# Delta rule on eight cores: the triangle inverses doubled in 32x32 blocks on four row groups, with the last doubling as one corner product per block

### What is the reference?

```python
strict = jnp.tril(jnp.ones((C, C), bool), -1)
A0 = -jnp.where(strict, jnp.einsum('bnid,bnjd->bnij', wk, wk) * L[:, None], 0.0)
A = jnp.linalg.inv(eye - A0)                   # unit lower triangle, 64x64, per head and chunk
intra = jnp.where(strict, jnp.einsum('bnid,bnjd->bnij', rk, wk) * L[:, None], 0.0)

def step(S, inp):                              # scanned over the chunks
    A_i, v_i, wk_i, rkg_i, wkg_i, intra_i = inp
    v_corr = A_i @ v_i
    wk_corr = A_i @ wk_i
    v_new = v_corr - wk_corr @ S
    o_i = rkg_i @ S + intra_i @ v_new
    S = gamma_C * S + wkg_i @ v_new
    return (S, o_i)
```

### Which lines change?

Levels 1 to 4 of the doubling now treat the four 32x32 diagonal blocks of a tile apart: A, AT and the masked matrices are kept as 128 partitions x 4 heads x 32 columns, and each product is 32x32x32, one at each of four row groups (16 products a call in place of 8). A second set of gram matrices is made for these blocks. The last doubling (32 to 64) becomes two products of 32x32 for each 64-block, that give its corner; ScalarE copies between them and puts the blocks and the corner together in a full inverse, whose other parts are set to zero once. The masks for blocks are copied at the start of the stage.

```diff
--- before.py
+++ after.py
@@ -1980,7 +1980,12 @@
     with Stage(nc, "drr") as R:
         four = lambda name: [R.sb(f"{name}{n}", [P, H, HALF]) for n in range(GROUP)]
         wkm = [R.sb(f"wkm{n}", [P, H, P]) for n in range(GROUP)]
-        nx, nxt, mt, A, AT, ma = (four(n) for n in ("nx", "nxt", "mt", "A", "AT", "ma"))
+        Q, BLOCKS = P // 4, 4
+        quarters = lambda name: [R.sb(f"{name}{n}", [P, H, Q]) for n in range(GROUP)]
+        nx, nxt, mt, A, AT, ma, across = (quarters(n) for n in ("nx", "nxt", "mt", "A", "AT", "ma", "across"))
+        inverse = four("inverse")
+        upper_q, nupper_q, nlower_q = (R.sb(n, [P, H, Q]) for n in ("upper_q", "nupper_q", "nlower_q"))
+        halves_q, eye_q = R.sb("halves_q", [P, LEVELS - 2, Q]), R.sb("eye_q", [P, Q])
         intra = [R.sb(f"intra{n}", [P, H, HALF]) for n in range(SLOTS)]
         cv = [R.sb(f"cv{n}", [P, 2, H, D]) for n in range(SLOTS)]
         nwk = [R.sb(f"nwk{n}", [P, P]) for n in range(SLOTS)]
@@ -1990,12 +1995,15 @@
         ws, outs = R.ps("ws", [P, CH]), R.ps("outs", [P, CH])
         ds = [R.ps(f"ds{n}", [P, CH]) for n in range(2)]
         gram = [x[:, 0:H * (HALF + 1)].rearrange("p (h j) -> p h j", h=H) for x in bank]
-        first = [x[:, 0:H * HALF].rearrange("p (h j) -> p h j", h=H) for x in bank]
-        second = [x[:, H * HALF:2 * H * HALF].rearrange("p (h j) -> p h j", h=H) for x in bank]
+        gram_q = [x[:, H * (HALF + 1):H * (HALF + 1) + H * Q].rearrange("p (h j) -> p h j", h=H) for x in bank]
+        first = [x[:, 0:H * Q].rearrange("p (h j) -> p h j", h=H) for x in bank]
+        second = [x[:, H * Q:2 * H * Q].rearrange("p (h j) -> p h j", h=H) for x in bank]
+        product = [x[:, 0:H * HALF].rearrange("p (h j) -> p h j", h=H) for x in bank]
         rows = lambda q: slice(HALF * q, HALF * (q + 1))
-
-        count = lambda g, s, n: ((LEVELS - 1) * g + s - 1) * GROUP + n + 1
-        count_A = lambda g, s, n: ((LEVELS - 2) * g + s - 1) * GROUP + n + 1
+        quarter = lambda r: slice(Q * r, Q * (r + 1))
+        own_columns = lambda r: slice(Q * (r % 2), Q * (r % 2 + 1))
+
+        count = lambda g, s, n: ((LEVELS - 2) * g + s - 1) * GROUP + n + 1
 
         along = lambda g, s: [2 * GROUP * (g - 1) + 2 * (s - 1) + n for n in range(2)] if g and s < LEVELS - 1 else []
         with Joined(nc) as block:
@@ -2007,9 +2015,10 @@
                     pool.tensor_tensor(wkm[t % GROUP][:, :, :], rkT[:, t * P:(t + 1) * P].unsqueeze(1).to_broadcast([P, H, P]),
                                        hmask[:, :].unsqueeze(2).to_broadcast([P, H, P]), ALU.mult).then_inc(R("wkm"), 1)
 
-                one = eye[:, :].unsqueeze(1).to_broadcast([P, H, HALF])
+                one = eye_q[:, :].unsqueeze(1).to_broadcast([P, H, Q])
                 for t in range(GROUP):
                     heads_apart(t)
+                pool.wait_ge(R("eye_q"), BLOCKS)
                 for g in range(GROUPS):
                     for n in range(GROUP):
                         t = GROUP * g + n
@@ -2034,6 +2043,10 @@
                         for q in range(2):
                             mm = nc.tensor.matmul(gram[n][rows(q), h, :], wkm[n][:, h, rows(q)],
                                                   rkT[:, t * P + q * HALF:t * P + (q + 1) * HALF + 1], start=True, stop=True)
+                    for h in range(H):
+                        for r in range(BLOCKS):
+                            mm = nc.tensor.matmul(gram_q[n][quarter(r), h, :], wkm[n][:, h, quarter(r)],
+                                                  rkT[:, t * P + r * Q:t * P + (r + 1) * Q], start=True, stop=True)
                     mm.then_inc(R("gram"), 1)
 
                 def both(dst, still, moving):
@@ -2041,6 +2054,14 @@
                     for h in range(H):
                         for q in range(2):
                             mm = nc.tensor.matmul(dst[rows(q), h, :], still[rows(q), h, :], moving[rows(q), h, :], start=True, stop=True)
+                    return mm
+
+                def each(dst, still, moving):
+
+                    for h in range(H):
+                        for r in range(BLOCKS):
+                            mm = nc.tensor.matmul(dst[quarter(r), h, :], still[quarter(r), h, :], moving[quarter(r), h, :],
+                                                  start=True, stop=True)
                     return mm
 
                 def times_m(g, s, n):
@@ -2049,24 +2070,40 @@
                         pe.wait_ge(R("mt"), t + 1)
                         pe.wait_ge(R("A_first"), t + 1)
                         pe.wait_ge(R("AT_first"), t + 1)
+                        pe.wait_ge(R("across"), t + 1)
                         pe.wait_ge(R("intra"), t + 1)
                     else:
-                        pe.wait_ge(R("A"), count_A(g, s - 1, n))
+                        pe.wait_ge(R("A"), count(g, s - 1, n))
                         pe.wait_ge(R("AT"), count(g, s - 1, n))
-                    mm = both(first[n], mt[n], A[n])
-                    mm.then_inc(R("pma"), 1)
+                    if s < LEVELS - 1:
+                        mm = each(first[n], mt[n], A[n])
+                        mm.then_inc(R("pma"), 1)
+                    else:
+                        for h in range(H):
+                            for q in range(2):
+                                mm = nc.tensor.matmul(first[n][quarter(2 * q + 1), h, :], across[n][quarter(2 * q), h, :],
+                                                      A[n][quarter(2 * q), h, :], start=True, stop=True)
+                        mm.then_inc(R("last_pma"), 1)
 
                 def times_a(g, s, n):
-                    pe.wait_ge(R("ma"), count(g, s, n))
                     if s < LEVELS - 1:
-                        both(first[n], AT[n], ma[n])
-                    mm = both(second[n], ma[n], AT[n])
-                    mm.then_inc(R("pa"), 1)
+                        pe.wait_ge(R("ma"), count(g, s, n))
+                        each(first[n], AT[n], ma[n])
+                        mm = each(second[n], ma[n], AT[n])
+                        mm.then_inc(R("pa"), 1)
+                    else:
+                        pe.wait_ge(R("last_ma"), GROUP * g + n + 1)
+                        for h in range(H):
+                            for q in range(2):
+                                mm = nc.tensor.matmul(second[n][quarter(2 * q), h, :], ma[n][quarter(2 * q + 1), h, :],
+                                                      AT[n][quarter(2 * q + 1), h, :], start=True, stop=True)
+                        mm.then_inc(R("last_pa"), 1)
 
                 def inverse_times(g, n):
                     t = GROUP * g + n
-                    pe.wait_ge(R("AT"), count(g, LEVELS - 1, n))
-                    mm = both(first[n], AT[n], vwk[:, t, :, :, :].rearrange("p h a d -> p h (a d)"))
+                    pe.wait_ge(R("inverse"), BLOCKS * (t + 1))
+                    pe.wait_ge(R("corner"), 2 * (t + 1))
+                    mm = both(product[n], inverse[n], vwk[:, t, :, :, :].rearrange("p h a d -> p h (a d)"))
                     mm.then_inc(R("vwk"), 1)
 
                 def turn(t):
@@ -2124,19 +2161,47 @@
 
             @block.scalar
             def _(act):
+                def last_level(g, n):
+                    t = GROUP * g + n
+                    act.wait_ge(R("last_pma"), t + 1)
+                    nc.scalar.activation(ma[n][:, :, :], first[n], ACT.Copy).then_inc(R("last_ma"), 1)
+
+                def blocks_home(g, n):
+                    t = GROUP * g + n
+                    act.wait_ge(R("AT"), count(g, LEVELS - 2, n))
+                    if t == 0:
+                        act.wait_ge(R("blank"), GROUP)
+                    for r in range(BLOCKS):
+                        nc.scalar.activation(inverse[n][quarter(r), :, own_columns(r)], AT[n][quarter(r), :, :],
+                                             ACT.Copy).then_inc(R("inverse"), 1)
+
+                def across_home(g, n):
+                    act.wait_ge(R("last_pa"), GROUP * g + n + 1)
+                    for q in range(2):
+                        nc.scalar.activation(inverse[n][quarter(2 * q), :, Q:HALF], second[n][quarter(2 * q), :, :], ACT.Copy,
+                                             scale=-1.0).then_inc(R("corner"), 1)
+
                 def outputs(t):
                     act.wait_ge(R("out_ps"), t + 1)
                     nc.scalar.activation(out[:, t, :], outs[:, 0:P], ACT.Copy).then_inc(R("out"), 1)
 
+                for r in range(BLOCKS):
+                    for dst, src in ((upper_q, upper), (nupper_q, nupper), (nlower_q, nlower)):
+                        nc.scalar.activation(dst[quarter(r), :, :], src[quarter(r), :, own_columns(r)], ACT.Copy).then_inc(R("masks_q"), 1)
                 for g in range(GROUPS):
                     for s in range(1, LEVELS):
                         if along(g, s):
                             outputs(GROUP * (g - 1) + s - 1)
                     for n in range(GROUP):
```

(31 more changed lines are left out.)

### Where does the old version spend its time?

How to read it: one execution, slowest core, us unless ns; L and a number is a source line. 1 busy time by engine, 2 the same in 40 slices (tenths; PEclk the granted TensorE clock), 3 DMA queues, 4 the chain that set the end, 5 groups by cost and what they waited for, 6 DMA issues and landing times. The chain is left out here.

```text
span 1412.3 us, 30266 instructions; the slowest of 8 cores (1391.2 to 1412.3 us)
## 1 busy us (share of the span) xinstructions
PE 1215.2 (86%) x12630; PEld 700.8 (50%) x12630; DVE 984.8 (70%) x1742; ACT 622.1 (44%) x1185; POOL 374.0 (26%) x351
## 2 busy tenths in 40 slices
PE   3776486999998874999999999996799779999996
PEld 1232165988897642443333333334467423455555
DVE  3899665777764566878899888903874784677754
ACT  1111153000001443557788888884476015555433
POOL 2455415222100234222111111011000471244442
PEclk8898695999997985778999999998699889999998
DMA  6000000000000505111000000002400292000000
GB/s 169 0 1 0 16 2 1 4 3 3 4 3 1 84 17 86 37 24 22 6 2 2 2 2 2 2 2 63 121 1 1 65 203 65 20 1 1 1 2 4
DMA packets 23832, 36.88 MB, mean 26 GB/s; under 512 B 6832, under 2 KB 19248, under 8 KB 22160
## 3 DMA queue, kind: packets, MB, share of 16 engines
q1 hardware_dynamic: 22256, 32.97, 10.4%
q0 software_dynamic: 1440, 1.98, 0.9%
HBM read 17.82 MB, written 0.13 MB: 13 GB/s over the span
## 5 line engine op out<-in xcount | busy, mean ns | idle before, releaser
L1691 DVE TENSOR_REDUCE caq_most<-caq_s 128x2 f32<-128x1024 f32 (+3 forms) x320 | 322.6, 1060 | 50.0 <-PE caq_s L1518 29.5
L1607 ACT ACTIVATE caq_pt<-caq_s 128x512 f32<-128x512 f32 (+3 forms) x640 | 299.3, 535 | 83.0 <-PE caq_s L1545 63.7
L1560 PE MATMUL caq_pv<-caq_pt,ca_vh 128*9 128x256 f32 (+2 forms) x2176 | 176.0, 397 | 0.6 <-ACT caq_pt L1607 0.5
L1537 PE MATMUL caq_s<-ca_qs,ca_ks 64*128 64x512 bf16 (+3 forms) x640 | 140.5, 362 | 14.7 <-ACT caq_pt L1607 7.7
L1512 PE MATMUL caq_s<-ca_ks,ca_qs 64*128 64x512 bf16 (+3 forms) x640 | 123.9, 374 | 10.0 <-PEq L40 6.3
L2663 POOL TENSOR_TENSOR ahead_room<-ahead_room 128x512 f32<-128x512 f32 x56 | 77.6, 1386 | 122.7 <-ACT ahead_room L2642 122.7
L2671 DVE TENSOR_REDUCE bas_most<-bas_s 128x2 f32<-128x1024 f32 x64 | 78.3, 1224 | 44.6 <-PE bas_s L2504 44.6
L1668 POOL TENSOR_TENSOR caq_rden<-caq_sums,caq_minus 128x16 f32<-128x16 f32 x16 | 46.5, 2906 | 224.7 <-ACT caq_sums L1628 224.7
L2642 ACT ACTIVATE ahead_room<-bas_s 128x1024 f32<-128x1024 f32 x64 | 65.5, 1024 | 89.1 <-PE bas_s L2522 89.1
L1512 PEld LDWEIGHTS caq_s<-ca_ks,ca_qs 64*128 64x128 bf16 x640 | 32.8, 95 | 112.1 <-issue 57.4
L1537 PEld LDWEIGHTS caq_s<-ca_qs,ca_ks 64*128 64x128 bf16 x640 | 49.2, 95 | 67.6 <-ACT caq_pt L1607 53.6
(11 more groups left out here) (418 smaller groups left out, 2419.2 us busy)
## 6 DMA issues: line engine op xcount, KB each, us to landing
ba_kT<-ahead_v SPq DMA_DIRECT2D x16, 256.0 KB, 5.1
ba_kT<-ahead_room SPq DMA_DIRECT2D x16, 256.0 KB, 5.2
ca_qs<-ca_parts SPq DMA_DIRECT2D x42, 64.0 KB
ahead_v<-in_ba_cos SPq DMA_DIRECT2D x4, 512.0 KB, 14.9
ahead_v<-in_ba_sin SPq DMA_DIRECT2D x4, 512.0 KB, 15.0
ca_ks<-ca_parts POOLq DMA_DIRECT2D x24, 64.0 KB, 5.8
ca_ks<-ca_parts SPq DMA_DIRECT2D x24, 64.0 KB
bak_w<-in_ba_w SPq DMA_DIRECT2D x8, 192.0 KB, 4.1
```

The lines of the kernel that those rows point to most:

```text
L1537: mm = nc.tensor.matmul(s2[job % RING][:, lo:CH], ks[half(h), 2 * q + a, k * P:(k + 1) * P], qs[half(h), 2 * q + a, c * CH + lo:(c + 1) * ...
L1560: mm = nc.tensor.matmul(pv[h * VW:h * VW + USED, lo:hi], vh[:, k, HEADS * q + h, :], pt[n % SLOTS][:, h, lo:hi], start=k == 0 and lo == 0, ...
L1607: nc.scalar.activation(pt[n % SLOTS][:, 2 * a + h, lo:CH], s2[job % RING][:, lo:CH], ACT.Exp, scale=scale).then_inc(S("emptied"), 1)
L1691: nc.vector.tensor_reduce(most[b % 2][:, 2 * a:2 * a + 2, i, k:k + 1], s1[u % UNITS][:, :, 0:T_.width(u)], AX.X, ALU.max).then_inc(S("max" ...
```

### How fast was the old version?

| | us |
|---|---|
| median of 3 executions | 1413.14 (1408.15 to 1447.84) |
| profiled execution, its own time | 1414.22 |
| its span (slowest core, core 4) | 1412.3 |
| spans of the eight cores | 1391.2 to 1412.3 |
| PE busy in the span | 1215.2 (86%) |
| VectorE (DVE) busy | 984.8 (70%) |
| ScalarE (ACT) busy | 622.1 (44%) |
| the line of the doublings' products, L2043, first to last start | 252.4 to 426.4 |

### What happened to the run time?

New time over old: 1.053, so slower.

The changed kernel took 1493.35 us in the median (1486.82 to 1534.36, 4 runs), against 1425.08 us for the kernel before on the same chips. The ratio is 1.053 (95% interval 1.048 to 1.058): slower, where 1424 us, a change of under 1%, was forecast. The profiled execution took 1488.55 us, with a span of 1486.4 us on core 6.

A forecast was written before the change was run, and what follows sets the result against it. The prediction took TensorE to set the pace in the delta rule's stage, about 180 of 1412 us. Terms of +4, +3, +3, +2 and -3 us made about +10 us: 1424 us, range 1388 to 1495.

The forecast's parts named there:

- About 15 ns an instruction, or 0.48 us a call, the same as before: Doublings' helper calls: 32 instructions of 32 columns at half the time each, against 0.47 us before; 192 calls, about +4 us.
- The sum: Delta rule stage: calls +4, grams +3, last doubling +3, setup +2, VectorE's smaller operations -3; altogether about +10 us.
- The forecast's slow side: Doublings' calls: instructions keep 29 ns, calls double, kernel over 1500 us; slower by over 2% had chance 0.37.
- The last doubling, +3 us net: Last doubling: saves TensorE 7 us in all; seven ScalarE copies of up to 0.28 us a tile take back somewhat more.
- The extra grams, +3 us: Gram matrices for the blocks: some 0.5 us more for a tile, mostly under VectorE's masks, +3 us.
- the setup, +2 us: Setup of masks and blanks: adds +2 us.

The follow-up runs named there:

- filler kernel: The changed kernel with three unread bf16 products of 256 columns ahead of each call of levels 1 to 4: 1506.88 us, ratio 1.067.

### Why was the prediction wrong?

- **The main cause.** Cutting the blocks to 32x32 doubled the weight loads and matmuls of the doubling's levels 1 to 4, and instructions reach TensorE only in portions of 128 pairs (one weight load and one matmul each), one portion in 3.4 to 4.1 us, which is 27 to 32 ns a pair. In these levels of the first group (four of the 16 tiles) there are 1536 pairs in place of 768: 41.2 us in place of 22.9 us, with TensorE stopping 1.5 to 2.1 us in the middle of a call after every 128 pairs. The changed kernel with its block matrices in bf16 has one pair a product and not two: these levels took 20.8 us, and the kernel 0.998 of before, against 1.053 with fp32. With four copies of each tile's last doubling moved from ScalarE to VectorE, the smaller blocks alone still cost 4% (1.045 of before with them, 1.004 without).
- **"About 15 ns an instruction, or 0.48 us a call, the same as before".** The forecast took a helper call (one product for each block of a tile, 32 matmuls in place of 16) to last as long as before, as four row groups run side by side. This step failed, and not in the array. A call started every 0.42 us even at the 1.2 GHz level (272.06 to 272.48 us in the trace), and every 0.29 us at full clock (261.03 to 261.32), so four row groups did run together, better than forecast. The sum then took the array's time for the call's time. The kernel before used a portion in 128 x 29 ns = 3.7 us, about as fast as portions come, and it never stopped; the instruction packets in its trace (five in 23 us of its levels 1 to 4) show only what it used. In the first group all that the array gained beyond that pace turned into idle time.
- **The forecast's slow side, over 1500 us if the instructions keep their 29 ns.** It had nearly the right price for a pair, 41.2 us / 1536 = 27 ns, and nearly the right time (1493 us, at the upper end of the range 1388 to 1495), but as a condition of the array, which is not what held the pair at that price. That the number came near is luck.
- **The clock, which the sum held at 1.00.** This was missed. TensorE was busy for 6.00 of 6 us at 252 to 258 us and for 1.79 of the next 6; the granted clock fell from 1.00 to 0.81 there and to 0.50, the 1.2 GHz level, from 264 to 297 us; it was 0.61 over the whole stage, before 0.94. Products that the edit doesn't touch kept TensorE busy for longer: the state chain's and the inverse's went from 23.1 + 17.1 + 15.3 + 13.7 + 8.8 = 78.0 us to 30.2 + 22.6 + 20.3 + 18.9 + 14.3 = 106.3 us, +28 us. It follows from the idle array: with three added products of 256 columns before each call, whose result nobody reads, the clock stayed at 1.00 in the first group. It is not the first cause: with the clock back these levels took 48.4 us and not less, and the bf16 kernel ran at 0.64 in them and was no slower than before. In each later group the 1648 pairs of levels 1 to 4 would take 44 us at the first group's 27 ns a pair, an estimate, where they took 46.4 to 48.4 us; so the low clock can have cost these levels 2 to 4 us a group at most. What it cost in the last level and behind it was not separated. The Trainium skill, "TensorE: Matmul & The Clock Gate", section What's actually happening, has the busy array at 2.4 GHz and the idle one at 1.2 GHz; the trace agrees, with 1.00 and 0.50.
- **The last doubling, +3 us net, as ScalarE's copies take back what TensorE saves and some more.** Mis-sized. The corner alone (the new last doubling, with 64x64 products in the other levels) took 1.027 (1.016 to 1.037). ScalarE spends 4 x 307 ns on the diagonal blocks of a tile and 0.28 us on the copy that TensorE's next product needs, one after the other, 1.62 us a tile, and the last level with what follows grew from 7.7 to 12.1 us in the first group. With those four copies on VectorE the corner took 1.004 (0.999 to 1.008), and the whole change 1.045 (1.036 to 1.053). The error was to count ScalarE's copies as work beside the path; they stood ahead of it in the engine's order.
- **The extra grams, +3 us, and the setup, +2 us.** TensorE spent 8.2 us on the 32-column grams, and 13.3 us in place of 10.4 on the others, in busy time; what that did to the stage's time was not separated. The first mask came 5 us later in the profiled core (250.9 against 245.5 us), on another core than before, so the setup is known only to a few us.
- **The account of the stage, by stretches of the two traces.** From the first mask to the last output it grew by 68 us: 18 us in levels 1 to 4 of the first group (22.9 to 41.1 us), 27 us in those of the three later groups (39.2, 37.7 and 39.2 to 46.4, 48.4 and 47.8 us), 14 us from the last level to the next group's first mask (three times, 7.4 to 7.7 us before and 11.6 to 12.6 us after), and the other 9 us between masks and products and behind the last group.
- **The same 68 us by what TensorE did:** +37 us of its idle time that ends with "issue"; +28 us on the untouched chain and inverse products; +11 us on grams; +7 us of waiting for ScalarE in the last level; -17 us on the doublings' products (155.2 to 138.0 us), together +66 us. These terms sort TensorE's time and do not say what the stage would gain if one went away; the busy times are modelled, so a few us of agreement are luck.

The Trainium skill, "Runtime: NRT & Kernel Launch", section Instruction fetch mechanics, says that instructions are refilled in blocks of 16 KiB, 256 instructions, and that crossing a block is mostly hidden. The block agrees with this trace: 128 weight loads and 128 matmuls between two stops, packets of about 16 KB. That it is hidden holds for the kernel before, at 29 ns a pair; at 9 to 13 ns a pair it does not, and 1.5 to 2.1 us show at each block. The measurement decides.

### What carries over to other kernels?

Before cutting products into smaller tiles, count instructions: where a stage already uses a weight load and matmul pair in some 30 ns, as here, more and smaller pairs cannot run faster than instructions arrive, whatever the array can overlap. Products that need one pair and not two did pay here (1.053 to 0.998 with bf16, which takes array time away as well). An idle array also let the clock fall, which made products dearer that were not changed. A copy handed to another engine is off the path only if nothing that the path needs stands behind it in that engine's order.

### What did the runs show of the hardware that was not expected?

- Instructions reach TensorE in portions of 128 pairs, one in 3.4 to 4.1 us, in the fp32, the bf16 and the filler kernel alike. At full speed a portion of the fp32 kernel was used in about 1.4 us, with 2.1 us of standing still behind it. The twelve packets between 255 and 300 us took 1.7% of 16 engines' 45 us, about 1.0 us each, so most of the 3.7 us is not the transfer; what fills the rest no run shows.
- Four row groups with 32x32 tiles ran an fp32 instruction in 9 ns at full clock, and 13 ns at 1.2 GHz, against 29 ns for 64x64 tiles on two positions at full clock.
- A ScalarE copy of 32x128 fp32 took 307 ns out of SBUF. Out of PSUM, 32x128 took 265 ns and 128x128 277 ns: a quarter of the partitions saves next to nothing. VectorE needed 217 ns for the 32x128 out of SBUF.
- With batches of eight tiny 32x32 pairs added between the 64x64 products of the kernel before, each batch cost 0.28 us; how much of this is the change of tile size stays open.
